# The last two chunks of a sharded item softmax in two groups of rows, and its stores from two queues

### Which function is being tuned?

```python
B, S, H = (512, 200, 512); ITEMS, HIST = (12500, 50)
q = last_memory @ We.T
k = jnp.einsum('bsh,ih->bsi', all_memory, Ue)
score = jnp.einsum('bsh,h->bs', jnp.tanh(q[:, None, :] + k), Ve[0])
attn = jax.nn.softmax(score, axis=1)
ctx = jnp.einsum('bs,bsh->bh', attn, all_memory)
cat = jnp.concatenate([ctx, last_memory], axis=1)
logits = cat @ item_matrix_transpose          # 1024 x 12500
logits = logits.at[rows, mask].set(-1e9)      # 50 masked items a row
return jax.nn.softmax(logits, axis=1)
```

### Which lines change?

The order of the late chunks is turned: the eleven other chunks are closed first, and the two fillers last. The fillers get another shape. A visit of the pair takes 32 of the 64 rows (a group) for both sides and both chunks, so that for each slice of features there are four products with 32 weight columns each, at lanes 0, 32, 64 and 96, where there were two with 64. Their results lie in two banks of `k_ps`, one for each group. The maximum and the sum of the eleven chunks are spread over lanes by products with 0/1 matrices, and joined with those of the pair for each group by itself, so that the first group can be scaled and stored while the second group's last visit runs. Each group's scaling still goes over all 128 lanes of the eleven chunks, the first group's into `scaled_first` (old item buffers), and the store takes 32 lanes of each side: SyncE those of the lower side, GpSimd those of the upper side; the pair's chunks go out by SyncE. Masks come into six places instead of two, most of them ahead; GpSimd no longer copies masks for the fillers, whose masks VectorE adds with the logits. GpSimd has 15 small steps in place of 6 at the start for the 0/1 matrices.

```diff
-    late = fillers + [early[n] for n in masked_early] + [early[-1]] + sorted(early[:MASKED_FROM])
+    late = [early[n] for n in masked_early] + [early[-1]] + sorted(early[:MASKED_FROM])
     HALF = P // 2
-    assert FILLERS == 2
-    order = [(1, c) for c in early + fillers] + [(0, c) for c in late]
+    GROUPS = 2
+    GROUP = B // GROUPS
+    assert FILLERS == 2 and GROUP * GROUPS * SIDES == P and late[-1] == FULL
+    SINGLES = len(late)
+    order = [(1, c) for c in early + fillers] + [(0, c) for c in late + fillers]
     FIRST_LATE = CHUNKS
+    FIRST_CLOSING = FIRST_LATE + SINGLES
...
-    slot_of += [RING + 2, RING + 1, RING, RING + 3, (EARLY - 1) % RING, EARLY % RING, RING + 4]
+    slot_of += [RING + 2, RING + 1, RING, RING + 3, (EARLY - 1) % RING, RING + 4, EARLY % RING]
...
+        MASK_PLACES = 6
+        mask_plan = [(by_dve_mask[0], 0), (by_dve_mask[1], 1)]
+        mask_plan += [(c, 2 + n) for n, c in enumerate(by_pool_mask[:4])]
+        mask_plan += [(by_dve_mask[2], 0), (by_dve_mask[3], 1), (by_dve_mask[4], 0), ("pair0", 1), ("pair1", 0)]
+        mask_plan += [(by_pool_mask[4], 2), (by_pool_mask[5], 3)]
+        mask_place = dict(mask_plan)
...
+        pieces = [slice(0, WIDTH), slice(WIDTH, 3 * WIDTH), slice(3 * WIDTH, 5 * WIDTH), slice(5 * WIDTH, 7 * WIDTH),
+                  slice(7 * WIDTH, SINGLE_COLS)]
+        BY_ACT = 2
...
-            for n, piece in enumerate(by_dve):
-                sp.wait_ge(scaled_dve, n + 1)
-                sp.dma_start(piece_of(piece), logits[:, pieces[piece]]).then_inc(stored_sp, 16)
-            sp.wait_ge(stored_sp, 16 * len(by_dve))
+            for group in range(GROUPS):
+                scaled = scaled_first if group == 0 else logits
+                dve_done = group * (len(pieces) - 1)
+                for n, cols in enumerate(pieces):
+                    if n == BY_ACT:
+                        sp.wait_ge(scaled_act, 2 * group + 1)
+                    else:
+                        dve_done += 1
+                        sp.wait_ge(scaled_dve, dve_done)
+                    first = group * GROUP
+                    sp.dma_start(piece_of(group, n, 0), scaled[first:first + GROUP, cols]).then_inc(stored_sp, 16)
+                    if n == len(pieces) - 2:
+                        sp.wait_ge(scaled_act, 2 * group + 2)
+                        sp.dma_start(pair_piece_of(group), logits[:, pair_cols(group)]).then_inc(stored_sp, 16)
+            sp.wait_ge(stored_sp, 16 * GROUPS * (len(pieces) + 1))
...
+            for c in by_dve_mask[:2] + by_pool_mask[:4]:
+                load_mask(c)
+            for n, c in enumerate(by_dve_mask[2:]):
+                pool.wait_ge(logits_out, early.index(by_dve_mask[n]) + 1)
+                load_mask(c)
+            for group in range(GROUPS):
+                pool.wait_ge(logits_out, early.index(by_dve_mask[3 + group]) + 1)
+                load_pair_mask(group)
+            pool.wait_ge(cat_made, 2)
+            add_mask(by_pool_mask[0])
+            add_mask(by_pool_mask[1])
+            for n, c in enumerate(by_pool_mask[4:]):
+                pool.wait_ge(mask_added, n + 1)
+                load_mask(c)
+            for c in by_pool_mask[2:]:
+                add_mask(c)
+            for group in range(GROUPS):
+                scaled = scaled_first if group == 0 else logits
+                dve_done = group * (len(pieces) - 1)
+                for n, cols in enumerate(pieces):
+                    if n == BY_ACT:
+                        pool.wait_ge(scaled_act, 2 * group + 1)
                     else:
...
+                        dve_done += 1
+                        pool.wait_ge(scaled_dve, dve_done)
+                    first = B + group * GROUP
+                    pool.dma_start(piece_of(group, n, 1), scaled[first:first + GROUP, cols]).then_inc(stored_pool, 16)
+            pool.wait_ge(stored_pool, 16 * GROUPS * len(pieces))
...
+            def pair_exp(group):
+                act.wait_ge(logits_out, EARLY + SINGLES + group + 1)
+                p = logits[:, pair_cols(group)]
+                nc.scalar.activation(p, p, ACT.Exp, scale=-1.0, bias=pair_own[:, group, 0:1],
+                                     accum_out=pair_terms[:, group, 0:1]).then_inc(pair_exp_made, 1)
+            def pair_factors(group):
+                act.wait_ge(singles_taken, 2)
+                act.wait_ge(pair_max_made, group + 1)
+                nc.scalar.activation(pair_factor[:, group], pair_own[:, group], ACT.Exp, scale=-1.0,
+                                     bias=pair_neg_max[:, group:group + 1]).then_inc(pair_factor_made, 1)
+            def scale_piece(group):
+                act.wait_ge(group_scale_made, group + 1)
+                scaled = scaled_first if group == 0 else logits
+                of = chunks_in(pieces[BY_ACT])
+                stats = slice(of[0][0], of[-1][0] + 1)
+                nc.scalar.activation(chunk_scale[:, group, stats], chunk_factor[:, stats], ACT.Copy,
+                                     scale=group_scale[:, group, 1:2]).then_inc(act_scale_made, 1)
+                act.wait_ge(act_scale_made, group + 1)
+                for stat, cols in of:
+                    made = nc.scalar.activation(scaled[:, cols], logits[:, cols], ACT.Copy,
+                                                scale=chunk_scale[:, group, stat:stat + 1])
                 made.then_inc(scaled_act, 1)
-                act.wait_ge(scaled_act, n + 1)
-                act.dma_start(piece_of(piece), logits[:, pieces[piece]]).then_inc(stored_act, 16)
-            act.wait_ge(stored_act, 16 * len(by_act))
+            def scale_pair(group):
+                act.wait_ge(group_scale_made, group + 1)
+                p = logits[:, pair_cols(group)]
+                nc.scalar.activation(p, p, ACT.Copy, scale=group_scale[:, group, 0:1]).then_inc(scaled_act, 1)
+            pair_exp(0)
+            pair_factors(0)
+            scale_piece(0)
+            pair_exp(1)
+            pair_factors(1)
+            scale_pair(0)
+            act.wait_ge(scaled_act, 2)
+            scale_piece(1)
+            scale_pair(1)
...
+            def pair_logits(group):
+                what = f"pair{group}"
+                dve.wait_ge(products_made, FIRST_CLOSING + group + 1)
+                dve.wait_ge(mask_added, len(by_pool_mask))
+                dve.wait_ge(mask_loaded[mask_place[what]], mask_wait(what))
+                nc.vector.tensor_tensor_reduce(logits[:, pair_cols(group)], mask_tile(what), pair_ps[:, group], -1.0,
+                                               LEAST_NEG, ALU.add, ALU.min, pair_own[:, group, 0:1]) \
+                    .then_inc(logits_out, 1)
+                dve.wait_ge(logits_out, EARLY + SINGLES + group + 1)
+                nc.vector.tensor_scalar(pair_parts[:, group, 1:5], quarter[:, 0:4], pair_own[:, group, 0:1], None,
+                                        ALU.mult).then_inc(parts_made, 1)
+            def take_singles():
+                dve.wait_ge(singles_crossed, 1)
+                nc.vector.tensor_copy(pair_own[:, :, 1], pair_ps[:, GROUPS, 0:2]).then_inc(singles_taken, 1)
+                nc.vector.tensor_copy(pair_terms[:, :, 1], pair_ps[:, GROUPS, 2:4]).then_inc(singles_taken, 1)
+            def pair_maximum(group):
+                dve.wait_ge(pair_max_crossed, group + 1)
+                nc.vector.tensor_reduce(pair_neg_max[:, group:group + 1], score_ps[:, 1, 5 * group:5 * (group + 1)],
+                                        AX_X, ALU.min).then_inc(pair_max_made, 1)
+            def pair_sums(group):
+                dve.wait_ge(pair_factor_made, group + 1)
+                dve.wait_ge(pair_exp_made, group + 1)
+                dve.wait_ge(singles_taken, 2)
+                if group > 0:
+                    dve.wait_ge(pair_sum_made, group)
+                nc.vector.tensor_tensor_reduce(factor_times_term[:], pair_factor[:, group], pair_terms[:, group],
+                                               1.0, 0.0, ALU.mult, ALU.add,
+                                               pair_sum[:, group:group + 1]).then_inc(pair_sum_made, 1)
+            def scales(group):
+                dve.wait_ge(pair_sum_crossed, group + 1)
+                nc.vector.reciprocal(pair_rec[:, group:group + 1], score_ps[:, 1, 12 + group:13 + group]) \
+                    .then_inc(rec_made, 1)
+                dve.wait_ge(rec_made, group + 1)
+                nc.vector.tensor_scalar(group_scale[:, group], pair_factor[:, group], pair_rec[:, group:group + 1], None,
+                                        ALU.mult).then_inc(group_scale_made, 1)
+            scaled_pieces = [0]
+            def scale_piece(group, n):
+                dve.wait_ge(group_scale_made, group + 1)
+                scaled = scaled_first if group == 0 else logits
+                for stat, cols in chunks_in(pieces[n]):
+                    made = nc.vector.tensor_scalar(scaled[:, cols], logits[:, cols], chunk_factor[:, stat:stat + 1],
```

(67 more changed lines are left out.)

### Where does the old version spend its time?

How to read it: one execution, slowest core, us unless ns; L and a number is a source line. 1 busy time by engine, 2 the same in 40 slices (tenths; PEclk the granted TensorE clock), 3 DMA queues, 4 the chain that set the end, 5 groups by cost and what they waited for, 6 DMA issues and landing times.

```text
span 393.3 us, 5795 instructions; the slowest of 8 cores (391.1 to 393.3 us)
## 1 busy us (share of the span) xinstructions
PE 377.7 (96%) x1737; PEld 271.6 (69%) x1737; DVE 276.8 (70%) x1048; ACT 242.5 (62%) x692; POOL 61.0 (16%) x82
## 2 busy tenths in 40 slices
PE   7999999999999999999999999999999999999970
PEld 4988887688875888884888857886886894333330
DVE  2388887787897598898589894898689887322233
ACT  2277878567784678777487774778586674022232
POOL 4056123223221232300000001000000000331000
PEclk9899999999999999999999999999999999999995
DMA  7993955445568455574536528192522799999918
GB/s 185 320 337 111 320 216 213 143 182 213 215 197 282 165 213 213 137 297 164 222 102 247 202 92 284 65 330 99 227 102 105 261 315 318 334 332 329 350 29 326
DMA packets 18128, 86.45 MB, mean 220 GB/s; under 512 B 4752, under 2 KB 5680, under 8 KB 9008
## 3 DMA queue, kind: packets, MB, share of 16 engines
q1 hardware_dynamic: 15504, 81.19, 58.3%
q0 software_dynamic: 1584, 3.23, 2.9%
q10 hardware_dynamic: 1008, 1.66, 1.4%
HBM read 81.26 MB, written 4.81 MB: 219 GB/s over the span
## 4 chain that ended last, share of the span: by engine, by line
PE 95%; DMA 2%; DVE 1%; ACT 0%; issue 0%; DVEq 0%
PE k_ps L879 68%; PE logit_ps L938 21%; PE k_ps L903 2%; DMA ue_raw<-ue_l 2%; PE score_ps L921 1%; DVE logits L853 1%; PE score_ps L949 0%; PE logit_ps L949 0%; ACT logits L630 0%; PE logit_ps L958 0%; DVEq L99 0%; PE score_ps L992 0%; ACT chunk_factor L634 0%; DVE row_rec L849 0%; DVE factor_times_sum L846 0%
## 5 line engine op out<-in xcount | busy, mean ns | idle before, releaser
L563 ACT ACTIVATE k_ps<-k_ps,q_t 128x200 f32<-128x200 f32 (+20 forms) x348 | 100.7, 353 | 30.0 <-PE k_ps L879 29.7
L702 DVE SCALAR_TENSOR_TENSOR weighted<-k_ps,cat_ve,weighted 128x512 f32<-128x512 f32 (+3 forms) x78 | 56.8, 728 | 52.1 <-ACT weighted L573 39.1
L938 PE MATMUL logit_ps<-items,cat_ve 128*64 128x512 f32 (+1 forms) x416 | 85.6, 568 | 0.0
L718 DVE CUSTOM_DVE_ANT_0 x<-x,attn 128x200 f32<-128x200 f32 (+16 forms) x336 | 82.0, 307 | 0.0
L879 PE MATMUL k_ps<-x_hi_other,ue_hi 128*128 128x512 f32 (+2 forms) x196 | 75.7, 386 | 0.0
L879 PE MATMUL k_ps<-x_lo_other,ue_hi 128*128 128x512 f32 (+2 forms) x196 | 75.4, 385 | 0.0
L879 PE MATMUL k_ps<-x_hi_other,ue_lo 128*128 128x512 f32 (+2 forms) x196 | 75.4, 385 | 0.0
L879 PE MATMUL k_ps<-x_hi_now,ue_hi 128*128 128x512 f32 x192 | 75.4, 393 | 0.0
L879 PE MATMUL k_ps<-x_lo_now,ue_hi 128*128 128x512 f32 x192 | 74.8, 390 | 0.0
L879 PE MATMUL k_ps<-x_hi_now,ue_lo 128*128 128x512 f32 x192 | 74.8, 390 | 0.0
L938 PEld LDWEIGHTS logit_ps<-items,cat_ve 128*64 128x64 f32 x416 | 28.4, 137 | 53.1 <-issue 52.6
(11 more groups left out here) (121 smaller groups left out, 397.7 us busy)
## 6 DMA issues: line engine op xcount, KB each, us to landing
items<-items_l SPq DMA_DIRECT2D x48, 1024.0 KB, 10.0
x<-x_l SPq DMA_DIRECT2D x22, 1024.0 KB, 6.3
probs_out<-logits SPq DMA_DIRECT2D x7, 256.0 KB, 4.1
mask_bias<-logits POOLq DMA_DIRECT2D x1, 1562.5 KB, 11.7
mask_now<-mask_bias POOLq DMA_DIRECT2D x12, 128.0 KB, 6.4
we_raw<-we_l SPq DMA_DIRECT2D x4, 256.0 KB, 9.1
x<-x_second_l SPq DMA_DIRECT2D x2, 512.0 KB, 10.4
items<-items_end SPq DMA_DIRECT2D x4, 212.0 KB, 23.8
```

The lines of the kernel that those rows point to most:

```text
L563: made = nc.scalar.activation(th[:, m, cols], th[:, m, cols], ACT.Tanh, bias=q_t[:, m, row:row + 1])
L702: nc.vector.scalar_tensor_tensor(w, th[:, m, cols], ve[:, m:m + 1], w, ALU.mult, ALU.add).then_inc(weighted_made, 1)
L718: made = nc.vector.tensor_tensor_reduce(xs, xs, attn_of(t)[:, cols], 1.0, 0.0, ALU.mult, ALU.add, pooled)
L938: made = nc.tensor.matmul(logit_ps[side * B:(side + 1) * B, bank, 0:w], cat[:, half * KT + k], items[slot][:, k, side, 0:w], start=(opens ...
```

### How long did it take before?

| | |
|---|---|
| median of 3 runs | 395.55 us (394.01 to 414.73) |
| the profiled execution, its own time | 395.14 us |
| span of its slowest core | 393.3 us (the cores: 391.1 to 393.3) |
| TensorE busy | 377.7 us, 96% of the span |
| VectorE, ScalarE, GpSimd busy | 276.8, 242.5, 61.0 us |
| granted clock of TensorE, mean | 0.983 to 0.987 of full speed |
| chain that ended last | 95% TensorE, 2% DMA, 1% VectorE |

### What was predicted before the run?

TensorE was taken to set the pace until about 379.9 us, item loads close behind. 379.6 + 8.2 + 0.8 + 1.3 + 3 + 0.8 gives 393.7, loads up to 1 us more; predicted 395.3 us, range 392.8 to 398.5.

### Did it help?

Slower: a run takes 1.1% more time than it did.

The changed kernel takes 398.61 us (median of 5 runs, 398.28 to 399.13), the kernel before 394.17 us: a ratio of 1.0109, interval 1.0088 to 1.0129. It is 4.4 us slower; the forecast was 395.3 us, in a range of 392.8 to 398.5. Five of the nine runs behind the experiments were made on three chips whose granted clock was lower in every run, the kernel before too (416 to 435 us), so that of them only the stretch after TensorE's last item product is read, beside the time of the kernel before on the same chip.

What follows compares the result with a forecast made beforehand.

Steps and rivals of the forecast that it cites:

- within 2%: Whole kernel: changed time within 2% of the kernel before, chance 0.88; faster by over 2% 0.03, slower by over 2% 0.09.
- The overlap itself: Last pair visits: the first group ends 3.44 us before the last product; its stores could start near 380, not 382.7 us.
- 3 to land: After the second group's scaling: the big final piece (1,642 columns, 420 KB) leaves only then and takes about 3 us.
- 0.8 to the end: End of the program: the sum's last term, 0.8 us after the final piece has landed.
- TensorE waits for the first group's maximum and sum inside the last visit: Last pair visit: TensorE waits about 1 us for these inputs, ending near 380.9 us.
- Four narrow products overlap as two wider ones do: Pair visits: four 32-column products overlap like two 64-column ones, so a visit stays at 3.44 us.
- the feared 409 us: Pair visits: four products with separate moving streams do not overlap; four visits take 6.9 us, not 3.44; slower by over 2%, 0.09.
- VectorE scales everything twice, and the second group ends near 389.9 us: Final scaling: about 4.1 us per group, 8.2 in all; the second group's scaling begins only near 385.8 us.
- May cost up to 1 us more: Last item loads: both last full chunks are needed by about 373 to 374.7 us, loads end at 374.3; up to 1 us.

### Why was the prediction wrong?

The forecast was that nothing is gained or lost (395.3 us); the kernel is 4.4 us slower, 398.61 against 394.17 us, just outside the range. The likeliest class, within 2%, came out; three terms of the sum were missing or too small. The main cause is that the change adds two costs outside the overlap that it makes. TensorE's last phase is 2.1 us longer on every core (51.1 for 49.0 us from the first late item product to the last), and up to 1.1 us more on cores that wait for items. And the end of the program is 1.9 us longer because GpSimd issues one of the last stores (with all ten of GpSimd's stores issued by SyncE the kernel takes 396.7 us). These are 4.0 to 5.1 us. The overlap itself, which was to hide 3.4 us, gives back only 0.4: from the last product to the end it is 13.6 us without GpSimd's part (8.65 + 4.95), and was 14.0 us. That leaves 3.6 to 4.7 us, where 4.4 were measured.

In the forecast's own sum, everything up to the last scaling came out near: 389.9 us were forecast and 389.45 measured. The miss stands behind it: 3.8 us were put down from there to the end of the span ("3 to land", "0.8 to the end"), and it took 7.05. That the longer phase of TensorE doesn't show in the sum is luck: the slowest core of the profiled run began its last phase at 328.6 us, where that of the kernel before began at 330.8. When a core gets there scatters by that much from core to core in the kernel before too (328.1 to 330.8 us).

- **"TensorE waits for the first group's maximum and sum inside the last visit: about 1 us."** The size is right for the last visit, but this step failed in its kind, and as much again was left out. A crossing is a tiny product that carries a maximum or a sum across lanes. There are four of them in the two last visits of the pair, two in each, and in the changed kernel none had to wait: the inputs were there. On a core without any item wait the two visits take 8.88 us, where two visits without a crossing take 7.09 (3.44 and 3.65), so 0.45 us a crossing and 1.8 of the 2.1 us by which TensorE's last phase grew. With each crossing made of four products of 32 columns, like the products around it, the two visits take 8.04 us, 0.24 a crossing. So about half of a crossing's price is the change of width, from 32 weight columns to 128 and back; what the rest is stays open. The Trainium skill ("TensorEngine Tiling (Array Packing)", Key Properties) says that changing the tiling mode drains the engine; the trace agrees in kind, with 0.45 us for a tiny product where the width changes and 0.24 where it doesn't.
- **"0.8 to the end."** This step failed. With GpSimd issuing one of the last stores, SyncE waits 2.4 us for the other engines after its own stores have landed, instead of 0.2, and from that landing to the end of the span it is 2.6 us. Stores by GpSimd as such are not the cost: with four of them in the kernel before, over 7 us ahead of the end, the time is 394.15 us. GpSimd's own last store had landed about 2 us before that wait was over; what GpSimd does in them is not in the rows and stays open.
- **"About 3 us to land."** This step failed too: SyncE's last store landed 4.4 us after the last scaling, and GpSimd's after 4.9. The forecast counted bytes at the old rate, and the new stores move them slower. In the kernel before, stores of all 128 lanes move 375 to 389 GB/s on the slowest core, with the DMA engines fully busy; in the changed kernel, where most stores take 32 lanes, it is 283 to 309 at a share of 0.96 to 1.00, and 257 to 311 at 0.91 to 1.00 with most of the first group's scaling left out. Three runs of the changed kernel with SyncE issuing stores of 128 lanes and half the columns, on chips with a lower clock, bring back 371 to 396 GB/s and an end some 1.4 us sooner after the last scaling (3.5 for 4.95 us). The kernel before with each store cut into halves of 64 lanes moves 220 to 279 GB/s and takes 3.6 to 4.1 us more; in one window nothing was left to issue and the DMA engines, busy to 0.99, moved 237. So the low rate is shown, and that it isn't issuing alone. Its cause is not: each of these edits changed the lanes of a store and its bytes together, and no run kept one of them. The Trainium skill ("SBUF — State Buffer", Door 1: The DMA port swizzle) says that lanes 0 to 31, and also 0 to 63, reach only half of the memory's 16 ports, and ("Can I just issue two DMAs to hit both halves?") that two transfers on the two halves hardly add up. The rates here agree in kind, though streams from both halves got more than half of the full rate. What the rate is worth in the changed kernel's time was not measured. Of the 1.4 us, all may be that SyncE issues 12 stores for 22: its last issue ended 0.4 us after the last scaling instead of 1.7.
- **Four narrow products overlap as two wider ones do.** Right. The pair's two visits with `last_memory` take 7.07 us, where two plain visits take 7.09; the feared 409 us did not come.
- **VectorE scales everything twice, and the second group ends near 389.9 us.** Right: 389.45 us, with the luck told above. From the last product to the last scaling it is 8.7 us and was 6.8. Of that 1.9 us, 1.3 is the first group's scaling on VectorE being in the way: with it left out the stretch is 7.3 us. Yet that run is only 0.8 us faster, since the transfers hold the end then.
- **"May cost up to 1 us more": the last item loads.** Right. In the profiled run three of eight cores wait 0.21 to 0.68 us for items at the last visits, where no core did before; that two full chunks are now needed at once is the forecast's reason, and no run tested it. Its slowest core is the one that waits most. With the four crossings made narrow the kernel still takes 398.33 us, and its slowest core waited 0.78 us for items, which is about what the narrow crossings had saved.

### What carries over to other kernels?

Splitting the last rows off to overlap their finish pays only by what the split leaves whole: each pass over all lanes is paid twice, the stores get more, smaller and narrower, and each tiny cross-lane product put into a stream of narrow products costs half a microsecond. Keep stores tall and large, and split columns instead, where the order of the work allows it, and read the rate at full DMA share, not the share alone. Look at the last wait of the queue that ends the program, and try the last transfer from another engine where that wait is long.

### What did the runs show of the hardware?

- A product of 128 weight columns and 1 to 5 moving columns between 32-column products costs TensorE 0.45 us; as four 32-column ones 0.24 us.
- Four 32-column f32 products with separate moving streams run side by side: 7.07 us for 64 recorded products of 512 columns, as long as two visits in 64-column pairs (7.09).
- Stores of all 128 lanes (256 KB and more, mostly): 371 to 396 GB/s; mostly of 32 lanes (128 and 205 KB): 257 to 311; of 64 lanes (128 and 154 KB): 220 to 279, with the DMA engines' share at 0.85 or more each time. Lanes and size of a store were not told apart.
- A last store from GpSimd: 2.4 us from the landing of SyncE's stores to the end of its wait for the others, against 0.2 us; the same engine's stores 7 us earlier cost nothing (394.15 us).
